# Columns instead of transposed rows for the biases, and another order in the prologue and first turn of an attention and channel-mix kernel

## The edit

The biases of q and k are loaded as columns of 2 contiguous values per partition (the rows of q's and k's weights are dealt to the partitions in the same order), v's as a column in the old order; the bias transpose on TensorE and its semaphore are gone. ScalarE shifts k's weight and normalises its tile before it sums v's rows, and takes the upper half of kf after that of `m`. TensorE transposes v's weight between the first and the second set of passes of `t`. GpSimd issues the loads of v's bias and of `mu` ahead of the first inverse deviation. In the first turn GpSimd squares `relu` ahead of the inverse deviation, and `project_t` waits for `relu` chunk by chunk.

```diff
-        bias_rows = sb("bias_rows", [3 * NC, P])
+        biases = sb("biases", [P, 3, NC])
...
             def project_t(b):
                 pe.wait_ge(x_lo_ready, 2 * b + 2)
-                if b > 0:
-
-                    pe.wait_ge(relu_ready, 2 * b)
                 for d in range(NC):
+                    if b > 0:
+
+                        pe.wait_ge(relu_ready, 2 * b - 1 + d)
...
-            def transpose_biases():
-                for n in QKV:
-                    pe.wait_ge(b_loaded[n], 16)
-                nc.tensor.transpose(psum[:, BIAS_BANK, 0:3 * NC], bias_rows[:, :], ident[0:3 * NC, 0:3 * NC]).then_inc(bias_ready, 1)
-
             pe.wait_ge(warm_zeroed, 1)
             stay_warm(WARM_UP)
             pe.wait_ge(consts_ready, 5)
-            transpose_biases()
             pe.wait_ge(w_loaded["kf"], 16)
             transpose_w("kf")
...
             last.then_inc(w_ready, 1)
-            pe.wait_ge(w_shifted["v"], 2)
-            transpose_w("v")
-
-            pe.wait_ge(shift_ready, 2)
...
                 t_pass(c, w_hi, x_hi, c == 0, False)
+            pe.wait_ge(w_shifted["v"], 2)
+            transpose_w("v")
             for c in range(NC):
                 pe.wait_ge(x_lo_ready, c + 1)
                 t_pass(c, w_hi, x_lo, False, False)
...
         def _(sc):
             for n, w_in in (("q", Wq), ("k", Wk)):
-                sc.dma_start(raw[n][:, :, :], w_in.rearrange("(o p) c -> p o c", p=P)).then_inc(w_loaded[n], 16)
+
+                sc.dma_start(raw[n][:, :, :], w_in.rearrange("(p o) c -> p o c", o=NC)).then_inc(w_loaded[n], 16)
             sc.preload_act_table(ACT.Exp)
 
-            for n in ("q", "k", "v"):
+            def totals(n):
                 sc.wait_ge(w_loaded[n], 16)
                 for o in range(NC):
                     nc.scalar.activation(scratch[n][:, o, :], raw[n][:, o, :], ACT.Copy,
                                          accum_out=row_total[:, QKV[n], o:o + 1]).then_inc(total_ready, 1)
+
+            totals("q")
+            totals("k")
...
             normalise(0, (3,))
-            upper_w("kf")
+            totals("v")
             sc.wait_ge(m_ready, 1)
...
             nc.scalar.activation(w_hi["m"][:, 1, :], psum[:, M_BANK[1], 0:D], ACT.Copy, scale=W_SCALE["m"]).then_inc(w_hi_ready, 1)
+            upper_w("kf")
             upper_w("v")
...
             def prepare(names, at):
...
-                dv.wait_ge(bias_ready, 1)
+                for n in names:
+                    dv.wait_ge(b_loaded[n], 16)
                 dv.wait_ge(mean_ready, at)
-                nc.vector.scalar_tensor_tensor(out=shift[:, these, :], in0=bias_of(names), scalar=UNIT,
+                nc.vector.scalar_tensor_tensor(out=shift[:, these, :], in0=biases[:, these, :], scalar=UNIT,
...
         def _(gp):
-            for n, b_in in (("q", bq), ("k", bk), ("v", bv)):
-                rows = slice(NC * QKV[n], NC * QKV[n] + NC)
-                gp.dma_start(bias_rows[rows, :], b_in.rearrange("(o p) -> o p", p=P)).then_inc(b_loaded[n], 16)
+            for n, b_in in (("q", bq), ("k", bk)):
+                gp.dma_start(biases[:, QKV[n], :], b_in.rearrange("(p o) -> p o", o=NC)).then_inc(b_loaded[n], 16)
...
-            inverse_deviation(0)
+            gp.dma_start(biases[:, QKV["v"], :], bv.rearrange("(o p) -> p o", p=P),
+                         allow_slow_non_contiguous=True).then_inc(b_loaded["v"], 16)
             for n, m_in in (("k", mu_k), ("r", mu_r)):
                 gp.dma_start(mu[n][:, :], m_in.rearrange("(p c) -> p c", c=NC)).then_inc(mu_loaded, 16)
+            inverse_deviation(0)
...
             for b in range(B):
-                if b == 0:
-                    inverse_deviation(2)
...
                     nc.gpsimd.tensor_tensor(act[:, o, :], relu[:, o, :], relu[:, o, :], ALU.mult).then_inc(act_ready, 1)
+                if b == 0:
+
+                    inverse_deviation(2)
```

More of the change, by code:

```diff
@@ L167, in attention_and_channel_mix_kernel @@
         mu_loaded, mu_left_ready = sem("mu_loaded"), sem("mu_left_ready")
-        bias_ready = sem("bias_ready")
         zeroed, consts_ready = sem("zeroed"), sem("consts_ready")
@@ L205, in attention_and_channel_mix_kernel @@
         M_BANK = (5, 2)
-        BIAS_BANK = 0
         W_SCALE = {"m": 1.0, "v": 1.0, "kf": 1.0, "r": 1.0, "vf": 0.5}
-        def bias_of(names):
-            at = NC * QKV[names[0]]
-            return psum[:, BIAS_BANK, at:at + NC * len(names)].rearrange("p (n o) -> p n o", o=NC)
         def by_chunk(n):
```

## What the kernel has to compute

```python
def reference(x, Wk, bk, Wq, bq, Wv, bv, W_r, W_k, W_v, mu_r, mu_k):
    xn = layernorm(x)                                  # over the last axis, eps 1e-5
    # attention
    k, q, v = xn @ Wk.T + bk, xn @ Wq.T + bq, xn @ Wv.T + bv
    scores = where(causal, q @ k.T * 256 ** -0.5, -inf)
    attn = softmax(scores) @ v
    # channel mix
    prev = concatenate([zeros, xn[:, :-1]], axis=1)
    r = sigmoid((mu_r * xn + (1 - mu_r) * prev) @ W_r.T)
    kk = (mu_k * xn + (1 - mu_k) * prev) @ W_k.T
    ffn = r * (square(relu(kk)) @ W_v.T)
    return x + attn + ffn
```

## Baseline

| | before |
|---|---|
| median of 3 runs | 355.49 us |
| the profiled execution's own time | 355.94 us |
| its span in the trace | 354.1 us |
| TensorE busy (matmul) | 348.5 us, 98% |
| VectorE busy | 308.8 us, 87% |
| ScalarE busy | 271.1 us, 77% |
| GpSimd busy | 212.4 us, 60% |
| granted TensorE clock, mean over the span | 1.00 |
| TensorE's share of the chain that ended last | 91% |

### One profiled run, no edit

One profiled execution on the slowest core, in us unless ns is written; L12 is line 12 of the kernel. 1 busy time (PEld: TensorE's weight loads), 2 busy tenths in 40 slices (PEclk: granted clock), 3 DMA queues, 4 the chain that ended last, 5 costly groups with the idle time before them and its releaser, 6 DMA issues.

```text
span 354.1 us, 7104 instructions
## 1 busy us (share of the span) xinstructions
PE 348.5 (98%) x2441; PEld 325.0 (92%) x2441; DVE 308.8 (87%) x672; ACT 271.1 (77%) x609; POOL 212.4 (60%) x178
## 2 busy tenths in 40 slices
PE   8999899999999999999999999999999999999996
PEld 6899899999899999989999998999999999999996
DVE  3799998989989899999989999898899989687855
ACT  4889779595977959697795968779597887958650
POOL 5474838295682839558283855828486582747551
PEclk9999999999999999999999999999999999999999
DMA  8606554685774758485565847657673744646003
GB/s 253 191 33 148 177 134 141 191 195 138 149 204 122 188 170 193 121 188 155 156 171 179 186 128 165 182 148 176 180 166 89 158 143 125 174 131 136 0 2 118
DMA packets 130291, 53.15 MB, mean 150 GB/s; under 512 B 108618, under 2 KB 126544, under 8 KB 130256
## 3 DMA queue, kind: packets, MB, share of 16 engines
q1 hardware_dynamic: 129552, 52.18, 56.1%
q10 hardware_dynamic: 544, 0.52, 0.6%
q0 software_dynamic: 160, 0.01, 0.0%
HBM read 27.14 MB, written 25.56 MB: 149 GB/s over the span
## 4 chain that ended last, share of the span: by engine, by line
PE 91%; ACT 4%; DMA 1%; POOL 1%; issue 1%; DVE 1%; DVEq 0%; POOLq 0%
PE psum L298 29%; PE psum L300 29%; PE psum L299 29%; PE psum L418 2%; DMA bias_rows<-in_L_attn_bv 1%; PE psum L380 1%; ACT probs L618 1%; POOL act_lo L950 1%; PE psum L366 1%; ACT prevr L543 1%; POOL bias_rows L880 0%; PE psum L341 0%; PE psum L443 0%; ACT xn L554 0%; POOL act L946 0%
## 5 line engine op out<-in xcount | busy, mean ns | idle before, releaser
L935 POOL TENSOR_TENSOR x_all<-x_all,gate 128x512 f32<-128x512 f32 x30 | 38.7, 1312 | 90.2 <-DVE x_all L813 90.2
L618 ACT ACTIVATE probs<-psum,neg_max 128x512 f32<-128x512 f32 (+1 forms) x64 | 33.5, 526 | 35.4 <-DVE neg_max L793 35.4
L906 POOL TENSOR_TENSOR mixk_lo<-mixk,mixk_hi 128x1024 fp32r<-128x1024 f32 x15 | 36.2, 2414 | 20.9 <-ACT mixk_hi L561 20.9
L298 PE MATMUL psum<-v_hi,pT_hi 128*128 128x256 f32 x160 | 45.6, 285 | 0.0
L299 PE MATMUL psum<-v_lo,pT_hi 128*128 128x256 f32 x160 | 44.3, 277 | 0.0
L300 PE MATMUL psum<-v_hi,pT_lo 128*128 128x256 f32 x160 | 44.2, 276 | 0.0
L950 POOL TENSOR_TENSOR act_lo<-act,act_hi 128x512 fp32r<-128x512 f32 x31 | 39.4, 1293 | 0.0
L906 POOL TENSOR_TENSOR mixr_lo<-mixr,mixr_hi 128x1024 fp32r<-128x1024 f32 x16 | 38.2, 2390 | 1.1 <-ACT mixr_hi L561 1.1
L298 PE MATMUL psum<-w_hi_vf,act_hi 128*128 128x256 f32 x128 | 35.6, 278 | 1.2 <-POOL act_lo L950 1.2
L946 POOL TENSOR_TENSOR act<-relu 128x512 f32<-128x512 f32 x32 | 32.7, 1042 | 5.7 <-ACT relu L625 5.7
L298 PE MATMUL psum<-w_hi_v,x_hi 128*128 128x256 f32 x128 | 35.6, 278 | 0.0
(11 more groups left out here) (129 smaller groups left out, 1258.3 us busy)
## 6 DMA issues: line engine op xcount, KB each, us to landing
prob_rows<-probs SPq DMA_DIRECT2D x15, 640.0 KB, 2.9
raw_w<-prob_rows SPq DMA_DIRECT2D x60, 160.0 KB, 4.2
x_all<-in_L_attn_x SPq DMA_DIRECT2D x15, 512.0 KB, 4.5
out<-x_all SPq DMA_DIRECT2D x15, 512.0 KB, 4.1
xn_rows<-xn SPq DMA_DIRECT2D x14, 512.0 KB, 2.6
raw_qk<-xn_rows SPq DMA_DIRECT2D x56, 128.0 KB, 3.3
x_all<-in_L_attn_x SPq DMA_DIRECT2D x2, 256.0 KB, 4.2
out<-x_all SPq DMA_DIRECT2D x4, 128.0 KB, 1.7
```

What stands on the lines that cost most here:

```text
L298: nc.tensor.matmul(dst, s_hi, m_hi, start=(n == 0), stop=False)
L618: nc.scalar.activation(probs[:, PROB_AT[i]:PROB_AT[i] + (i + 1) * P], score_tile(i, (i + 1) * P), ACT.Exp, bias=neg_max[:, i:i + 1], accum ...
L906: nc.gpsimd.tensor_tensor(lo[:, :, :], whole[:, :, :], f32(hi[:, :, :]), ALU.subtract).then_inc(lo_ready, 1)
L935: nc.gpsimd.tensor_tensor(x_all[:, b % SLOTS, two, :], x_all[:, b % SLOTS, two, :], gate[b % 2][:, two, :], ALU.add).then_inc(y_ready, 1)
```

## Measured

Slower: a run takes 1.3% more time than it did.

The changed kernel is slower: 360.31 us (360.05 to 360.63) against 355.60 us (355.31 to 355.82), a ratio of 1.0131 with a 95% interval of 1.0118 to 1.0144.

A forecast was written before the change was run, and what follows sets the result against it. The prediction took TensorE, busy 98% of the span, to bound the kernel. Its sum: 355.49 - 1.2 (wait for `act_lo`) - 0.1 (prologue) + 0.2 (ScalarE's chain in the first turn) = 354.4 us, range 353.6 to 355.3.

The forecast's parts named there:

- TensorE bounds the kernel: Whole span: TensorE, busy 98%, sets the time; only an idle stretch or a later start of its stream counts.
- The wait for `act_lo` in the first turn: First channel mix: with the squares ahead, `act_lo` ends near 35.0, before TensorE asks at 35.7; whole 1.2 us won.
- The prologue: Start of the kernel: last pass of `t` ends 0 to 0.3 us sooner, counted as 0.1 us won.
- 0.2 us lost behind it: First turn: v's later upper half may push ScalarE's chain by 0.4 us, of which TensorE feels perhaps 0.2.
- k's shift: Prologue: without v's sums and the bias transpose ahead, it comes about 0.9 us sooner, as do `m` and `x`'s transposes.
- The stall for kf's upper half: Prologue: kf's upper half, 0.57 us, now follows that of `m`, so the second chunk of `t` waits for it.
- The way to a slower time that the prediction named: Prologue: column loads land over 2 us later than the rows did, delaying the shift; 356.3 us; slower given 0.09.

## Review

### Why the prediction was wrong

The forecast was 354.4 us, 1.1 us less than before; measured were 360.31 us, 4.7 us more. The main cause: a smaller tile moved the weights. The bias rows took 512 bytes of each partition, the columns take 32, and the weight halves behind them came 480 bytes nearer to the activations that they are multiplied with. Every turn then took 21.14 instead of 20.79 us. With unused space that puts the weights back to their old addresses, and all edits kept, the kernel took 355.51 us instead of 360.31; with the weights moved alone and no instruction touched, the old kernel took 360.68 us instead of 355.8.

Point by point:

- TensorE bounds the kernel, "so only an idle stretch of TensorE or a later start of its stream is worth anything": this step failed. It took the pace of the matmuls for fixed. Four stages of a turn became longer by 0.06 to 0.11 us each (the channel mix from 2.72 to 2.83 us), with no idle time, at the same granted clock. Where TensorE is busy 98% of the span, its pace is the largest term of all, and the sum had no term for it. The diff held the hint: a tile of another size ahead of others, in a kernel with unused filler tiles between its operands.
- The wait for `act_lo` in the first turn, forecast as 1.2 us won: right in its mechanism, near in its size. The squares were done at about 31.65, the power followed from 31.82, `act_lo` ended at 35.62, and the wait was gone. With the weights at their old place, putting the deviation ahead of the squares again cost 1.02 us. What the forecast did not see is the second turn: with the weights at their old place TensorE comes to it sooner, waits for the second `act_lo`, and 0.37 us of the 1.34 us won in the first turn are gone. Together with the prologue this leaves 355.51 us beside 355.80 us of the kernel before, no clear gain where 1.1 us were forecast.
- The prologue, forecast as 0.1 us won and 0.2 us lost behind it: too kind. With the weights put back, the first product of `v` starts at 16.41 instead of 15.84, 0.57 us later, and the keys of the first turn stand 0.2 us more for ScalarE's exponentials. The forecast took k's shift to come 0.9 us sooner; it came 0.36 us sooner in the changed kernel, since the second half of the first `x` landed later (its statistics began at 6.45, before at 5.90) and VectorE reaches the shift only behind them. The stall for kf's upper half came as forecast, 0.46 us: in the list of counters m is second, and kf, now made after it, is counted too. The transposes of v's weight lie behind that stall. That the stall and these transposes use up what the earlier start won and make the 0.57 us is read from the timeline; neither was taken out alone.
- The way to a slower time that the prediction named, bias columns that land late: it did not come about. The loads of q's and k's biases landed 5.4 us after their issue, before 5.2, the later one at 7.4 us; the shift started at 8.11, when VectorE was free for it.

Summed: 4.85 us lost by the pace of the 14 turns between the last products of the scores in the first turn and in the fifteenth, and 0.68 us won up to the first of these marks, where the missing wait outweighs the prologue and the slower products of the first turn: 4.2 of the 4.3 us by which the span grew.

### What to carry to other kernels

A diff that adds, drops or resizes an on-chip tile moves every tile behind it: list the addresses before and after, and when matmuls get slower without a wait, put the old addresses back with unused space before looking at the edits. Do the reverse, too: move the tiles alone in the old kernel. And judge each edit with the placement held: here one worth 1.0 us was buried under a loss of nearly 5.

### What the runs showed of the hardware

The pace of the matmuls with weight tiles (float32r, the type of the upper and lower halves) depends on the distance between the weight tiles and tiles laid out ahead of them. With `w_hi_vf` 44,224 bytes behind `act_hi`, or 43,712 (512 less), the 24 products of a channel mix took 2.72 us; at 43,744 they took 2.83 us, and at 43,776 they took 2.88 us. Not every product feels it: those of `m` with `x` took 2.78 to 2.80 us in all these placements. The position of the weight tiles by itself does not decide it: with all tiles 32 bytes higher they stood, modulo 512, where the slow kernels with the weights 480 bytes lower had them, and the turn stayed at 20.79 us.

Which accesses meet is open. The trace has no row for it, and no run moved the streamed or the loaded operand against a third tile alone. The traces do show that two of the possible partners are not needed. From the first product of the gates to their last, the old kernel with only its weights moved takes 2.72 us instead of 2.64 in the first turn, where GpSimd is idle all the while in both runs, and 2.81 instead of 2.73 in the last turn, where no DMA runs in either. VectorE and ScalarE were at work each time, so they are not ruled out. The Trainium skill says on the page "SBUF — State Buffer", in the section "A bandwidth-pool intuition that's wrong (but worth ruling out)", that TensorE's weight loads have a second read port of their own, independent of the streamed operand's. No run here shows the ports. By that sentence alone one would not expect these two reads to disturb each other, and no run here shows that they do: the 2.72 to 2.88 us show only that the distance counts.
